# Scaling the masked attention tiles on ScalarE in all sixteen batches

### What is the reference?

```python
def _gat(inp, adj_mask, W, a):
    h = jnp.matmul(inp, W)
    f1 = jnp.matmul(h, a[:F_, 0])
    f2 = jnp.matmul(h, a[F_:, 0])
    e = jax.nn.leaky_relu(f1[:, :, None] + f2[:, None, :], ALPHA)
    if adj_mask is not None:
        e = jnp.where(adj_mask[None, :, :] > 0, e, NEG_INF)
    att = jax.nn.softmax(e, axis=2)
    h_prime = jnp.einsum('bij,bjf->bif', att, h)
    return jax.nn.elu(h_prime)

# out = relu(x' W1 + b1);  out = elu(_gat(out, None, W_fc, a_fc)) + out
# out = relu(out W2 + b2); out = relu(elu(_gat(out, adj, W_hand, a_hand)) + out);  x = x + out
# x = x + elu-GAT(relu(layernorm(x)), adj, W, a)
```

### Which lines change?

`SCALED` now names every batch. So in the batches 0 to 12 of both masked layers tile 0 too is made by ScalarE in `scale_row` and finished by VectorE in `prob_scaled`; `prob_alone` is never run. The five lists of `ORDER` are replaced by new ones, in which each step keeps its meaning; they were laid out with a longer time assumed for transfers to land. The diff, with the lists cut to a few of their lines:

```diff
-SCALED = (13, 14, 15)
+SCALED = tuple(range(16))
...
     "sync": """
-        load.0 load.1 load_t.0 weights load.2 load.3 load.4 load_t.3 weights_rest load.5 load.6 row0.3 load.7 load.9
-        load_t.4 row0.4 row0.5 load_t.5 load.8 load.10 load_t.6 row0.6 load.11 load_t.7 row1.3 row0.8 row0.7 row0.9
+        load.0 load.1 load_t.0 weights load.2 load.3 load.4 load_t.3 weights_rest load.5 load.6 row0.3 row0.4 load.7
+        load.8 load_t.4 row0.5 load_t.5 load_t.6 load.10 row0.6 load.9 load.11 load_t.8 row1.3 row0.7 row0.8 load.12
...
     "scalar": """
-        row1.2 h1_3.3 h2_0.0 h2_1.0 root1.8 args1.3 mlp2.1 att1_0.2 args2.0 h2_0.1 h2_1.1 row2.0 mlp1_0.4 prob2_1.0
-        prob2_2.0 att1_1.2 elu1_0.2 mlp1_1.4 args2.1 row2.1 root1.9 prob2_3.0 att1_2.2 att1_3.2 h1_0.4 elu1_1.2
+        mlp1_0.4 mlp1_1.4 args2.0 root1.7 h1_1.3 row2.0 h1_2.3 h1_3.3 prob2_0.0 prob2_1.0 prob2_2.0 args1.3 root1.8
+        mlp2.1 prob2_3.0 att1_0.2 att1_1.2 h2_0.1 h2_1.1 args2.1 elu1_0.2 att1_2.2 att1_3.2 row2.1 elu1_1.2
...
     "tensor": """
-        turn_o2.7 att1_1.10 mlp2.8 att1_2.10 att1_3.10 h2_0.8 h2_1.8 h1_0.11 h1_1.11 att3_0.6 turn2.7 mlp2.9 h3_0.7
-        h3_1.7 h2_0.9 h2_1.9 att3_1.6 mlp1_0.12 h1_2.11 mlp1_1.12 mlp1_0.13 h1_3.11 h1_0.12 att2_0.8 att2_1.8
+        mlp2.8 att1_0.10 h2_0.8 h2_1.8 att1_1.10 att1_2.10 turn2.7 att1_3.10 h3_0.7 h3_1.7 mlp1_0.12 h1_0.11
+        att3_0.6 mlp1_1.12 mlp1_0.13 h1_1.11 mlp2.9 h1_2.11 h1_3.11 h2_0.9 h2_1.9 att3_1.6 h1_0.12 att2_0.8 att2_1.8
```

More of the change, by code:

```diff
@@ L57 @@
-        load_t.14 row0.15 row3.8 row1.13 row3.9 row2.11 row3.10 row2.12 row1.14 row3.11 row1.15 row3.12
+        load.0 load.1 load_t.0 weights load.2 load.3 load.4 load_t.3 weights_rest load.5 load.6 row0.3 row0.4 load.7
+        load.8 load_t.4 row0.5 load_t.5 load_t.6 load.10 row0.6 load.9 load.11 load_t.8 row1.3 row0.7 row0.8 load.12
+        load_t.7 row1.4 row0.9 load_t.9 row1.5 row2.2 load.14 load.13 row2.3 row3.1 row0.10 load_t.10 load.15 row2.4
+        row1.6 row0.11 row2.5 row3.2 load_t.11 row1.7 load_t.12 row0.12 row3.3 load_t.13 row1.8 row0.13 row3.4
@@ L58 @@
+        row2.6 row1.9 row3.5 load_t.14 row2.7 row1.10 row0.14 row3.6 row2.8 row3.7 row2.9 row1.11 load_t.15 row2.10
+        row1.12 row0.15 row3.8 row1.13 row3.9 row2.11 row3.10 row2.12 row1.14 row3.11 row1.15 row3.12
     """,
     "gpsimd": """
-        max1.0 max1.1 max1.2 load_again.0 load_again.1 max1.3 max2.0 max2.1 move.2 max1.4 load_again.2 move_in.2
-        move.3 max3.0 move_in.3 max1.5 max2.2 move.4 load_again.3 max3.1 move_in.4 max2.3 move.5 move_in.5 max2.4
-        load_again.4 max2.5 max1.6 result.0 max1.7 max3.2 move.6 max3.3 move_in.6 max1.8 result.1 load_again.5
@@ L63 @@
[L63 to L67, removed]
@@ L68 @@
-        result.11 result.13 max3.14 max3.15 result.12 result.14 guard result.15
+        max1.0 load_again.1 max1.1 max1.2 max2.0 max1.3 max2.1 load_again.0 move.2 max1.4 move_in.2 move.3
+        load_again.2 move_in.3 max1.5 max3.0 max2.2 max2.3 max3.1 move.4 move_in.4 move.5 move_in.5 max2.4
+        load_again.4 max1.6 max2.5 load_again.3 max3.2 result.0 max1.7 move.6 max3.3 result.1 max1.8 load_again.5
+        move_in.6 max3.4 load_again.6 move.7 max2.6 result.3 max1.9 move_in.7 max3.5 max2.7 result.2 max1.10 move.8
@@ new lines @@
+        result.4 load_again.7 load_again.8 move_in.8 max3.6 move.9 move_in.9 max2.8 max3.7 move.10 load_again.9
+        max1.11 move_in.10 max2.9 max2.10 result.5 max1.12 max3.8 move.11 max1.13 load_again.10 result.6 max3.9
+        move_in.11 move.12 move_in.12 max2.11 max3.10 result.7 max2.12 result.8 load_again.11 load_again.12 result.9
+        load_again.13 max1.14 max2.13 max3.11 max1.15 max3.12 max2.14 max3.13 load_again.14 result.11 result.10
+        max2.15 load_again.15 max3.14 max3.15 result.12 result.13 result.14 guard result.15
@@ L116 @@
-        prob2_2.15 prob2_3.15 att2_1.14 elu2_1.14 att3_0.13 att3_1.13 elu3_0.13 elu3_1.13 att2_0.15 elu2_0.15
-        root2.14 turn2.14 h3_0.14 h3_1.14 att2_1.15 elu2_1.15 args3.14 prob3_0.14 prob3_1.14 prob3_2.14 root2.15
-        turn2.15 prob3_3.14 h3_0.15 h3_1.15 args3.15 att3_0.14 prob3_0.15 prob3_1.15 prob3_2.15 prob3_3.15 elu3_0.14
-        att3_1.14 elu3_1.14 att3_0.15 elu3_0.15 att3_1.15 elu3_1.15
+        root1.3 mlp1_0.2 h1_2.0 h1_3.0 h1_0.1 args1.0 mlp1_1.2 h1_1.1 h1_2.1 h1_3.1 row1.0 root1.4 root1.5 args1.1
@@ new lines @@
+        att1_0.0 h1_0.2 h1_1.2 row1.1 root1.6 mlp1_0.3 att1_1.0 att1_2.0 att1_3.0 h1_2.2 h1_3.2 elu1_0.0 elu1_1.0
+        att1_0.1 att1_1.1 att1_2.1 elu1_0.1 args1.2 mlp2.0 mlp1_1.3 att1_3.1 row1.2 elu1_1.1 h2_0.0 h2_1.0 h1_0.3
+        mlp1_0.4 mlp1_1.4 args2.0 root1.7 h1_1.3 row2.0 h1_2.3 h1_3.3 prob2_0.0 prob2_1.0 prob2_2.0 args1.3 root1.8
+        mlp2.1 prob2_3.0 att1_0.2 att1_1.2 h2_0.1 h2_1.1 args2.1 elu1_0.2 att1_2.2 att1_3.2 row2.1 elu1_1.2
+        prob2_0.1 prob2_1.1 att2_0.0 prob2_2.1 h1_0.4 h1_1.4 h1_2.4 prob2_3.1 h1_3.4 root1.9 att2_1.0 elu2.0 args1.4
@@ new lines @@
+        att1_0.3 att1_1.3 att1_2.3 elu1_0.3 att1_3.3 elu1_1.3 root2.0 att2_0.1 mlp1_0.5 mlp1_1.5 att2_1.1 turn2.0
+        mlp2.2 elu2.1 h1_0.5 h1_1.5 h1_2.5 h1_3.5 h3_0.0 h3_1.0 root1.10 args1.5 h2_0.2 h2_1.2 att1_0.4 att1_1.4
+        args3.0 elu1_0.4 row3.0 root2.1 prob3_0.0 args2.2 prob3_1.0 turn2.1 att1_2.4 att1_3.4 mlp2.3 h3_0.1 h3_1.1
+        h2_0.3 h2_1.3 elu1_1.4 args2.3 mlp1_0.6 prob3_2.0 prob3_3.0 prob2_0.2 prob2_1.2 prob2_2.2 mlp1_1.6 args3.1
+        prob2_3.2 att1_0.5 att1_1.5 att1_2.5 att1_3.5 elu1_0.5 elu1_1.5 att3_0.0 att3_1.0 elu3.0 prob2_0.3 prob2_1.3
@@ new lines @@
+        prob2_2.3 prob2_3.3 att2_0.2 att2_1.2 mlp2.4 elu2.2 h1_0.6 h2_0.4 h2_1.4 prob3_0.1 prob3_1.1 prob3_2.1
+        att2_0.3 root1.11 prob3_3.1 args2.4 root2.2 h1_1.6 h1_2.6 h1_3.6 root1.12 mlp1_0.7 args1.6 mlp2.5 mlp1_1.7
+        att2_1.3 turn2.2 elu2.3 h2_0.5 h2_1.5 prob2_0.4 mlp1_0.8 att3_0.1 prob2_1.4 prob2_2.4 prob2_3.4 args2.5
+        h3_0.2 mlp1_1.8 h1_0.7 h3_1.2 h1_1.7 att3_1.1 elu3.1 h1_2.7 att2_0.4 args3.2 root1.13 h1_3.7 prob2_0.5
+        prob2_1.5 prob2_2.5 prob2_3.5 args1.7 att1_0.6 root2.3 prob3_0.2 prob3_1.2 turn2.3 prob3_2.2 att2_1.4
@@ new lines @@
+        att1_1.6 prob3_3.2 att1_2.6 att1_3.6 elu1_0.6 elu1_1.6 h1_0.8 h1_1.8 h1_2.8 h1_3.8 h3_0.3 elu2.4 root1.14
+        h3_1.3 att3_0.2 att3_1.2 args3.3 elu3.2 att2_0.5 att2_1.5 mlp1_0.9 mlp1_1.9 elu2.5 att1_0.7 att1_1.7
+        elu1_0.7 args1.8 turn2.4 root2.4 h1_0.9 att1_2.7 att1_3.7 prob3_0.3 prob3_1.3 prob3_2.3 prob3_3.3 h3_0.4
+        h3_1.4 elu1_1.7 mlp2.6 args3.4 h1_1.9 mlp1_0.10 mlp1_1.10 att3_0.3 att3_1.3 h2_0.6 h2_1.6 elu3.3 h1_2.9
+        h1_3.9 args2.6 args1.9 root2.5 prob3_0.4 att1_0.8 att1_1.8 prob3_1.4 prob3_2.4 prob3_3.4 turn2.5 att1_2.8
@@ new lines @@
+        att1_3.8 root1.15 h3_0.5 h3_1.5 h1_0.10 prob2_0.6 prob2_1.6 args3.5 mlp2.7 prob2_2.6 prob2_3.6 h1_1.10
+        h1_2.10 h1_3.10 elu1_0.8 h2_0.7 h2_1.7 elu1_1.8 args2.7 att3_0.4 prob3_0.5 args1.10 att3_1.4 prob3_1.5
+        prob3_2.5 elu3.4 att2_0.6 att2_1.6 prob3_3.5 elu2.6 prob2_0.7 prob2_1.7 prob2_2.7 att1_0.9 att1_1.9 att1_2.9
+        att1_3.9 root2.6 prob2_3.7 elu1_0.9 turn2.6 elu1_1.9 h3_0.6 h3_1.6 att3_0.5 att3_1.5 args3.6 att2_0.7 elu3.5
+        mlp1_0.11 att2_1.7 elu2.7 mlp2.8 h2_0.8 h2_1.8 mlp1_1.11 root2.7 prob3_0.6 prob3_1.6 prob3_2.6 prob3_3.6
@@ new lines @@
+        turn2.7 att1_0.10 att1_1.10 att1_2.10 att1_3.10 args2.8 elu1_0.10 elu1_1.10 h3_0.7 h3_1.7 args3.7 h1_0.11
+        att3_0.6 h1_1.11 mlp1_0.12 mlp1_1.12 mlp1_0.13 mlp2.9 prob2_0.8 h1_2.11 prob2_1.8 h1_3.11 prob2_2.8
+        prob2_3.8 args1.11 h2_0.9 att3_1.6 h2_1.9 elu3.6 prob3_0.7 prob3_1.7 args2.9 h1_0.12 att2_0.8 att2_1.8
+        prob3_2.7 elu2.8 h1_1.12 prob3_3.7 h1_2.12 mlp2.10 h2_0.10 h2_1.10 prob2_0.9 prob2_1.9 h1_3.12 prob2_2.9
+        prob2_3.9 mlp1_1.13 args2.10 root2.8 args1.12 att3_0.7 att3_1.7 turn2.8 att2_0.9 att2_1.9 elu3.7 h3_0.8
@@ new lines @@
+        h3_1.8 elu2.9 prob2_0.10 prob2_1.10 prob2_2.10 prob2_3.10 args3.8 att1_0.11 att1_1.11 att1_2.11 att1_3.11
+        elu1_0.11 elu1_1.11 root2.9 h1_0.13 turn2.9 att2_0.10 h1_1.13 h1_2.13 att2_1.10 h1_3.13 elu2.10 args1.13
+        h3_0.9 h3_1.9 prob3_0.8 prob3_1.8 prob3_2.8 att1_0.12 att1_1.12 prob3_3.8 elu1_0.12 att1_2.12 att1_3.12
+        args3.9 elu1_1.12 att3_0.8 att3_1.8 elu3.8 mlp2.11 h2_0.11 h2_1.11 mlp1_0.14 mlp1_1.14 prob3_0.9 prob3_1.9
+        prob3_2.9 prob3_3.9 turn2.10 att1_0.13 root2.10 args2.11 att1_1.13 att1_2.13 att1_3.13 h3_0.10 elu1_0.13
@@ new lines @@
+        elu1_1.13 h3_1.10 att3_0.9 att3_1.9 args3.10 mlp2.12 prob2_0.11 prob2_1.11 prob2_2.11 prob2_3.11 h2_0.12
+        h2_1.12 mlp1_0.15 mlp1_1.15 h1_0.14 elu3.9 args2.12 att2_0.11 att2_1.11 elu2.11 h1_1.14 h1_2.14 h1_3.14
+        prob3_0.10 prob3_1.10 prob3_2.10 mlp2.13 h1_0.15 root2.11 prob3_3.10 h2_0.13 h2_1.13 h1_1.15 turn2.11
+        prob2_0.12 args1.14 h1_2.15 h1_3.15 h3_0.11 h3_1.11 prob2_1.12 args2.13 prob2_2.12 prob2_3.12 prob2_0.13
```

(97 more changed lines are left out.)

133 lines of the change are left out of this document (2 added, 131 removed).

### Where does the old version spend its time?

How to read it: one execution, slowest core, us unless ns; L and a number is a source line. 1 busy time by engine, 2 the same in 40 slices (tenths; PEclk the granted TensorE clock), 3 DMA queues, 4 the chain that set the end, 5 groups by cost and what they waited for, 6 DMA issues and landing times. The chain is left out here.

```text
span 431.1 us, 8586 instructions
## 1 busy us (share of the span) xinstructions
PE 406.7 (94%) x2460; PEld 344.5 (80%) x2460; DVE 358.2 (83%) x1227; ACT 316.9 (73%) x764; POOL 85.3 (20%) x141
## 2 busy tenths in 40 slices
PE   5999999989999999899999899999899999999783
PEld 4788779867977988778898678898588799979772
DVE  7687878959799898979998776989958789888974
ACT  2537668766878958786878778687758788879873
POOL 0002010440431102314134241004310220030102
PEclk9999999999999999999999999999999999999997
DMA  6844432674654324536156554245831131121001
GB/s 183 279 125 149 148 121 100 139 173 103 176 145 99 124 75 124 134 114 167 53 130 173 115 146 99 77 121 150 149 72 25 55 94 51 49 56 46 25 27 52
DMA packets 30227, 47.93 MB, mean 111 GB/s; under 512 B 4960, under 2 KB 14816, under 8 KB 30176
## 3 DMA queue, kind: packets, MB, share of 16 engines
q1 hardware_dynamic: 20496, 24.78, 19.6%
q0 software_dynamic: 7680, 19.93, 19.6%
q10 hardware_dynamic: 2000, 2.63, 1.8%
HBM read 37.23 MB, written 10.09 MB: 110 GB/s over the span
## 5 line engine op out<-in xcount | busy, mean ns | idle before, releaser
L1609 PE MATMUL bank<-ext,prob 128*128 128x129 f32 x1024 | 121.4, 276 | 2.0 <-DVE prob L1265 1.8
L1609 PEld LDWEIGHTS bank<-ext,prob 128*128 128x128 f32 x1024 | 118.4, 192 | 5.7 <-DVE prob L1265 2.4
L1513 PE MATMUL bank<-ext,prob 128*128 128x257 f32 x512 | 116.2, 381 | 1.1 <-DVE prob L1238 1.1
L1513 PEld LDWEIGHTS bank<-ext,prob 128*128 128x128 f32 x512 | 95.8, 191 | 17.4 <-issue 2.5
L1265 DVE SCALAR_TENSOR_TENSOR prob<-prob,square,mask_t 128x512 f32<-128x512 f32 x98 | 69.4, 741 | 2.0 <-ACT prob L906 1.8
L1502 PE MATMUL bank<-wfc_sb,o_t 128*128 128x259 f32 x256 | 61.8, 382 | 0.4 <-ACT o_t L838 0.4
L757 POOL PARTITION_ALL_REDUCE fmax<-fmax_col x48 | 22.6, 472 | 189.2 <-DVE fmax_col L1192 189.1
L906 ACT ACTIVATE prob<-row,square 128x512 f32<-128x512 f32 x78 | 52.2, 716 | 5.2 <-DMA row<-row_scratch 5.1
L1502 PEld LDWEIGHTS bank<-wfc_sb,o_t 128*128 128x128 f32 x256 | 46.7, 190 | 10.7 <-issue 4.9
L958 ACT ACTIVATE e<-y,minus_one 128x512 f32<-128x512 f32 (+1 forms) x70 | 48.0, 688 | 1.7
L1319 DVE SCALAR_TENSOR_TENSOR u<-e,y 128x512 f32<-128x512 f32 (+1 forms) x70 | 43.6, 636 | 5.9 <-ACT e L962 2.6
(11 more groups left out here) (107 smaller groups left out, 540.6 us busy)
## 6 DMA issues: line engine op xcount, KB each, us to landing
row<-row_scratch SPq DMA_DIRECT2D x36, 256.0 KB, 3.3
moments_row<-moments_scratch SPq DMA_DIRECT2D x13, 512.0 KB, 3.7
blocks_scratch<-u_turned POOLq DMA_DIRECT2D x44, 128.0 KB, 2.9
o_t<-blocks_scratch POOLq DMA_DIRECT2D x11, 512.0 KB, 6.3
x_in<-in_x SPq DMA_DIRECT2D x16, 256.0 KB, 3.9
x_res<-in_x POOLq DMA_DIRECT2D x16, 256.0 KB, 3.8
out<-y_out POOLq DMA_DIRECT2D x15, 256.0 KB, 2.9
normed<-in_x_t SPq DMA_DIRECT2D x14, 256.0 KB, 4.3
```

Source lines behind the costliest of these rows:

```text
L1513: last = nc.tensor.matmul(filled[:, 0:H + 1], gat1.targets(b, t, c), gat1.features_and_one(b, t), start=(t == 0), stop=(t == C - 1))
L1609: last = nc.tensor.matmul(filled[:, e * (D + 3):e * (D + 3) + D + 1], L.targets(b, t, c), L.features_and_one(b, t), start=(t == 0), stop=( ...
```

### What were the times without the change?

| | |
|---|---|
| median of three runs | 431.6 us |
| profiled execution | 432.93 us, span 431.1 us |
| TensorE (PE) busy | 406.7 us, 94% of the span |
| TensorE weight load (PEld) | 344.5 us, 80% |
| VectorE (DVE) busy | 358.2 us, 83% |
| ScalarE (ACT) busy | 316.9 us, 73% |
| GpSimd (POOL) busy | 85.3 us, 20% |
| mean granted TensorE clock | 0.991 of full speed |

### Faster or slower?

New time over old: 0.989, so faster.

The kernel after the change takes 425.5 us, the median of four runs (423.71 to 425.86); the kernel before, on the same chip, 431.7 us (431.28 to 432.09). The ratio is 0.989 with a 95% interval of 0.9849 to 0.993; it is given with the result and is not the quotient of the two medians, which is 0.9856. The profiled execution took 425.52 us, its span is 423.7 us against 431.1 us.

A forecast was written before the change was run, and what follows sets the result against it. TensorE, busy 94% of the span, was taken to bound the kernel through the middle. A gain of 3 us less 1 us given back took 431.6 us to 429.6 us, range 425.8 to 434.5 us.

The forecast's parts named there:

- That VectorE falls by 13.1 us and TensorE stays the bound: Tile 0 of 13 batches in two layers: VectorE loses 32.4 us, gains 19.3 us, reaching about 345 us; TensorE's work unchanged.
- ScalarE's gain: Scaling 26 more tiles at 716 ns each adds 18.6 us to ScalarE, bringing it to about 335.5 us.
- the saved 13.1 us of VectorE: VectorE's saving is not on the path; it helps only where TensorE waits for VectorE or runs thinly fed.
- A gain of 3 us less 1 us given back: TensorE's middle: 3 us gained, 1 us given back, so 431.6 - 2.0 = 429.6 us.
- three stretches of 40 us: Parts of the middle that fall short: TensorE lacks 1.91 + 1.84 + 1.83 = 5.6 us out of 120.
- new gaps: New lists also open gaps of the same kind, since 40 us stretches already differ by nearly 2 us.
- landing waits: TensorE's waits for moved blocks to land, 3.0 us of the 5.6 us; a new order should close most.
- The split of the gain: In TensorE's middle, the new order closes most of 3.0 us of landing waits, a less loaded VectorE part of the rest.
- The strongest way to the other side: ScalarE, needed before every masked tile, evicts TensorE's banks later; 434.4 us if the order gains nothing. Chance of slower overall: 0.35.
- the longer chain of tile 0: First tile's chain grows from 552 + 693 to 716 + 741 ns in 26 places, plus handover; half of 5.5 us reaches TensorE.

### Why was the prediction right in its direction and too small?

**The main cause.** The gain comes from the two parts together, and from neither alone. With the new lists and the old division the kernel took 430.5 us (ratio 0.9993); with the new lists and VectorE relieved of the same 12 us, by leaving out one operation of tile 0 and without any work added to ScalarE, it took 424.7 us (ratio 0.9869, 0.9822 to 0.9917); the whole change took 425.5 us. So under the new lists the relief of VectorE is worth about 5 us, and that is the measured gain. Under the old lists the same relief brought nothing measurable (0.9994, 0.9953 to 1.0036), and the work added to ScalarE cost 6.3 us by itself (437.2 us, ratio 1.0133). The new lists turn the relief into time, and they take up ScalarE's added work at a price of about 1 us or less. That the two parts act only together is shown by these runs; through which of TensorE's waits they do is read from one profiled execution of each kernel.

**Direction and bounds.** The forecast was 429.6 us with a range of 425.8 to 434.5 us. The median of 425.5 us lies 0.3 us below that range; by the ratio, 0.989 x 431.7 = 427.0 us, it lies inside. The gain is 6.2 us by the medians and 4.7 us by the ratio, where 2.0 us were forecast.

**That VectorE falls by 13.1 us and TensorE stays the bound** was right: the durations of the tiles stayed at 741 and 716 ns, VectorE fell by 12.1 us to 346.1 us, and TensorE's busy share rose from 94% to 96%. ScalarE's gain was put at 18.6 us and was 12.3 us, since the sum multiplies a mean duration and the records of neighbouring instructions overlap. Right, too, was the reading that the saved 13.1 us of VectorE do not count as such, but only where TensorE waits.

**A gain of 3 us less 1 us given back** is the term that was mis-sized. It was read from three stretches of 40 us in which TensorE lacked 5.6 us. Of these 5.6 us all but 0.3 us went away, and hardly any new gaps opened: from 80 to 400 us TensorE's idle time fell from 7.9 to 2.7 us. That is 5.2 us where 2 us were put down.

**What TensorE waited for in those stretches was misread.** The forecast counts all 3.0 us of landing waits into the 5.6 us. Only 1.8 us of them lie there; the other 1.2 us stand at 182 us, in a stretch that the sum does not name. Of the 5.6 us, 3.3 us were waits that VectorE ended, and from 80 to 400 us these were 4.4 us, more than the landings. So the larger share fell to the part of the change that the forecast gave the smaller share.

**The clock was left out of the sum.** After the longest of the landing waits, 1.83 us, the profiled execution before ran at 1.2 GHz for a while, which cost about 1.7 us more. The window row that the prediction rested on showed it, a granted clock of 0.96 in the stretch from 280 to 320 us: 0.04 x 40 = 1.6 us. A reader of the waits alone counted half of what this wait cost. For the medians it matters little: only three of 26 later executions of the kernel before list a clock as low as this one's 0.991.

**The split of the gain was wrong.** The larger part was given to the lists ("an order that assumes longer landings should close most of those 3.0 us") and the smaller to VectorE. The lists alone left 1.5 of the 3.0 us of landing waits and gained nothing in time; with VectorE relieved as well the wait was 0.9 us, and in the whole change 0.2 us. A landing starts when VectorE has turned the blocks, which would make the relief and the landing one chain; no run tests that link by itself. Moving only the two waiting `mlp2` steps later, by hand, put the same wait (3.2 us) on the eviction behind them, and the kernel was not faster (434.8 us).

**The strongest way to the other side** was that ScalarE, with more to do, evicts TensorE's banks later, priced at 2.8 us by the longer chain of tile 0. Under the old lists ScalarE's load costs more than that, 6.3 us, and with the chain of tile 0 as it was, so the price was worked out from the wrong thing. Later evictions are seen (TensorE waited 2.2 us for them with the new division under the old lists, 0.3 us before), but they are a part of the cost only. With the lists laid out for the load, 1 us of it or less is left.

### What carries over to other kernels?

In a kernel whose engines run fixed lists, moving work between engines and the lists must be judged as a pair: here the new division alone was 8.5 us slower, the lists alone changed nothing, and both gained 5 to 6 us. Before giving up a change of division after a trial with the old order, or crediting an order with the gain, run the four corners. Before a sum gives a share of some stretches' idle time to a wait, look whether the wait lies in them. When counting what a TensorE wait costs, look at the granted clock behind it, and when closing a wait, follow its chain: a step that is put later takes its wait to the step behind it.
